# Attention and routed FFN on eight cores: order of values, tanh, norm and statistics in the step schedule

## What was changed

Seven edits. TensorE's values follow the scores of a double step directly, ahead of the fills, except in the first double step of a unit. The tanh runs 7 steps after its FFN group instead of 4, and h 6 instead of 5. In rows 1 to 3 the statistics are a first pass over x (tile every 6 steps), finished once for 16 tiles; x is then read again for router product and norm (every 10 steps). The reciprocal root starts from the half-negated variance and has three operations a round in place of four. In row 0 the transposes of tiles 8 to 15 are emptied by VectorE, router products go two a step from step 13, and scaling and store follow them. Routing of later rows is 18 steps later, the first FFN due times 6, the budget 1.02 instead of 1.012. Some waits of VectorE on its own earlier operations go.

```diff
-        f0, f1 = 84, N - WIN - 30
+        f0, f1 = 90, N - WIN - 30
@@ streams: order of the gathers' transposes
         for i in range(len(ff) - 20, 0, -20):
+            if ff[i][0].a == 0:
+                continue
...
     def route_slot(self, r):
-        return 86 if r == 0 else (r - 1) * self.ROW + 428
+        return 92 if r == 0 else (r - 1) * self.ROW + 446
...
-            part = [Group("tr", 0, t, 0, 8, 1, ev="a") for t in range(4 * j, 4 * j + 4)]
+            part = [Group("tr", 0, t, 0, 8, 1, ev="a" if j < 2 else "v") for t in range(4 * j, 4 * j + 4)]
...
-        bud = total * 1.012 / self.N
+        bud = total * 1.02 / self.N
...
-    def ln_slot(rr, b):
-        return (rr - 1) * plan.ROW + 64 + 34 * b
+    def ln_slot(rr, t):
+        return (rr - 1) * plan.ROW + 70 + 6 * t
+
+    def norm_slot(rr, t):
+        return (rr - 1) * plan.ROW + 178 + 10 * t
...
-        dvq[t].append(("dot", 0, t))
-        poq[t + 1].append(("base", 0, t))
-        spq[t + 14].append(("xw", 0, t))
-    dvq[ST].append(("score", 0, 0))
+        dvq[13 + t // 2].append(("dot", 0, t))
+        poq[14 + t // 2].append(("base", 0, t))
+        spq[18 + t // 2].append(("xw", 0, t))
+    dvq[22].append(("score", 0, 0))
     for rr in range(1, R):
...
+        for t in range(ST):
+            s0 = ln_slot(rr, t)
+            spq[max(0, s0 - 9)].append(("x", rr, t))
+            dvq[s0].append(("stat", rr, t))
+            s0 = norm_slot(rr, t)
+            spq[s0 - 7].append(("x", rr, ST + t))
+            dvq[s0].append(("dot", rr, t))
+            acq[s0 + 2].append(("xn", rr, t))
+            poq[s0 + 2].append(("base", rr, t))
+            spq[s0 + 4].append(("xs", rr, t))
+            spq[s0 + 6].append(("xw", rr, t))
+        dvq[ln_slot(rr, ST - 1) + 2].append(("fin", rr, 0))
+        dvq[norm_slot(rr, ST - 1) + 2].append(("score", rr, 0))
...
-        poq[g.s1 + 2].append(("send", g, 0))
+        poq[g.s1 + 3].append(("send", g, 0))
...
-    f1_at = {lag: collections.defaultdict(list) for lag in (2, 3, 4, 5)}
+    f1_at = {lag: collections.defaultdict(list) for lag in (2, 3, 7, 6)}
@@ tensor_program
-            first = True
+            first = s % ST == 0
@@ scalar_program
-            for g in f1_at[4][s]:
+            for g in f1_at[7][s]:
@@ vector_program: fin
-                ch(v.tensor_mul(na_b, r_sb[:, two], r_sb[:, two]))
-                ch(v.tensor_mul(na_b, na_b, ve_b))
-                ch(v.tensor_scalar(na_b, na_b, -0.5, 1.5, ALU.mult, ALU.add))
-                ch(v.tensor_mul(r_sb[:, two], r_sb[:, two], na_b))
+                ch(v.tensor_mul(na, r_sb[:, two], r_sb[:, two]))
+                ch(v.tensor_mul(na, na, hn))
+                ch(v.scalar_tensor_tensor(r_sb[:, two], na, 1.5, r_sb[:, two], ALU.add, ALU.mult))
...
-            for g in f1_at[5][s]:
+            for g in f1_at[6][s]:
```

More of the change, by code:

```diff
@@ L13 @@
 U32 = mybir.dt.uint32
-I32 = mybir.dt.int32
 AF = mybir.ActivationFunctionType
@@ L114, in streams @@
                         qk.append(Group(kd, r, p, j, 8, 4, lo + (hi - lo) * (i + 1) / 8,
-                                        w + 1 if r or p > 1 else 22))
+                                        w + 1 if r or p > 1 else 24))
             for j in range(4):
@@ L304, in build_program @@
              "wq", "wk", "wv", "wo", "wqc", "wkc", "wvc", "woc", "wqb", "wkb", "wvb", "wob", "sq", "z", "th", "h",
-             "fin", "dot", "xn", "bs", "ones", "st", "srow", "sbc", "rkh", "gt", "gl",
+             "fin", "stat", "dot", "xn", "bs", "ones", "st", "srow", "sbc", "rkh", "gt", "gl",
              "comb", "cs", "cr", "idx"]
@@ L345, in build_program @@
     st_sb, mv_sb = sb("st_sb", [128, 4, 2, 6]), sb("mv_sb", [128, ST, 2])
-    ve_sb, na_sb = sb("ve_sb", [128, 4]), sb("na_sb", [128, 4])
+    hn_sb, na_sb = sb("hn_sb", [128, ST]), sb("na_sb", [128, ST])
     r_sb, nmr_sb, r1p_sb, dot_sb = (sb(n, [128, ST]) for n in ("r_sb", "nmr_sb", "r1p_sb", "dot_sb"))
@@ L354, in build_program, with x_there @@
     idx_u, idx2_u = sb("idx_u", [128, 2, NMS], U32), sb("idx2_u", [128, 2, NMS, 2], U32)
-    rc_sb, sh_sb = sb("rc_sb", [128, 2, 4]), sb("sh_sb", [128, 4], I32)
+    rc_sb, sh_sb = sb("rc_sb", [128, 2, 4]), sb("sh_sb", [128, ST], U32)
     def x_tile(rr, t):
         return x0_sb[:, t, :] if rr == 0 and t < 14 else x_sb[:, t % 2, :]
-    def x_there(eng, rr, t):
+    def x_there(eng, rr, t, again):
         if rr == 0:
@@ L364, in x_there @@
         else:
-            eng.wait_ge(sems[f"xa_{t % 2}"], 16 * (8 * (rr - 1) + t // 2 + 1))
+            eng.wait_ge(sems[f"xa_{t % 2}"], 16 * (16 * (rr - 1) + 8 * again + t // 2 + 1))
     def xn_place(rr, t):
@@ L379, in fins @@
     def fins(rr, t):
-        return t // 4 + 1 if rr == 0 else 4 + 8 * (rr - 1) + t // 2 + 1
+        return t // 4 + 1 if rr == 0 else 4 + rr
     ps_s = [est.enter_context(nc.psum_tensor(f"ps_s{k}", [128, 2 * QCH], F32)) for k in range(2)]
@@ L478, in build_program @@
             spq[t - 3].append(("xs", 0, t))
-        dvq[t].append(("dot", 0, t))
-        poq[t + 1].append(("base", 0, t))
-        spq[t + 14].append(("xw", 0, t))
-    dvq[ST].append(("score", 0, 0))
+        dvq[13 + t // 2].append(("dot", 0, t))
+        poq[14 + t // 2].append(("base", 0, t))
+        spq[18 + t // 2].append(("xw", 0, t))
+    dvq[22].append(("score", 0, 0))
     for rr in range(1, R):
[L484 to L496, removed]
+        for t in range(ST):
[11 more added lines that the diff above has]
+        dvq[norm_slot(rr, ST - 1) + 2].append(("score", rr, 0))
     for rr in range(R):
-        s0 = ST + 1 if rr == 0 else ln_slot(rr, ST // 2 - 1) + 12
+        s0 = 23 if rr == 0 else norm_slot(rr, ST - 1) + 5
         every = 1 if rr == 0 else 2
@@ L502, in build_program @@
         spq[s0 + 4].append(("sbc", rr, 0))
-        acq[s0 + 3].append(("gate", rr, 0))
+        acq[s0 + 5].append(("gate", rr, 0))
         for hf in range(2):
@@ L566, in build_program @@
         if g.kind == "tr":
-            spq[max(s, ln_slot(g.r, ST // 2 - 1) + 16)].append(("xt", g, i))
+            spq[max(s, norm_slot(g.r, ST - 1) + 16)].append(("xt", g, i))
         else:
@@ L604, in x_in @@
                 return
+            again, t = divmod(t, ST)
             if rr == 1 and t < 2:
                 row0_gone(sp)
-            sp.wait_ge(sems[f"xw_{t % 2}"], 16 * (8 * (rr - 1) + t // 2))
+            if again or t >= 2:
+                sp.wait_ge(sems["stat"], ST * rr + (ST if again else t - 1))
+            if again or t < 2:
+                sp.wait_ge(sems[f"xw_{t % 2}"], 16 * (8 * (rr - 1) + again * (t // 2)))
             eng.dma_start(out=x_tile(rr, t), in_=x_hbm[rr, t * 128:(t + 1) * 128, :]
@@ L1007, in xn @@
             act.wait_ge(sems["fin"], fins(rr, t))
+            x_there(act, rr, t, 1)
             act.wait_ge(sems[f"xs_{i}"], 16 * n)
@@ L1027, in chunk @@
         def chunk(j):
+            mine = [t for t in range(4 * j, 4 * j + 4) if at["tr", 0, t, 0].ev == "a"]
             for t in range(4 * j, 4 * j + 4):
                 xn(0, t)
-                if t % 4:
+                if t - 1 in mine:
                     empty(at["tr", 0, t - 1, 0])
-            empty(at["tr", 0, 4 * j + 3, 0])
+            if 4 * j + 3 in mine:
+                empty(at["tr", 0, 4 * j + 3, 0])
             for kd in "kq":
@@ L1067, in stat @@
         def stat(rr, t):
-            x_there(ve, rr, t)
+            x_there(ve, rr, t, 0)
             for hf in range(2):
                 ch(v.bn_stats(st_sb[:, t % 4, hf, :], x_tile(rr, t)[:, hf * 512:(hf + 1) * 512]))
+            after()
+            v.bn_aggr(mv_sb[:, t, :], st_sb[:, t % 4].rearrange("p a c -> p (a c)")
+                      ).then_inc(sems["stat"], 1)
         def fin(rr, t):
-            w = 4 if rr == 0 else 2
+            w = 4 if rr == 0 else ST
+            ve.wait_ge(sems["stat"], T(rr, t + w))
             two = slice(t, t + w)
-            ve_b, na_b, sh_b = ve_sb[:, 0:w], na_sb[:, 0:w], sh_sb[:, 0:w]
-            for i in range(t, t + w):
-                ch(v.bn_aggr(mv_sb[:, i, :], st_sb[:, i % 4].rearrange("p a c -> p (a c)")))
+            hn, na, sh = hn_sb[:, 0:w], na_sb[:, 0:w], sh_sb[:, 0:w]
             mean, var = (mv_sb[:, two, k:k + 1].rearrange("p t c -> p (t c)") for k in range(2))
[L1080 to L1083, removed]
+            ch(v.tensor_scalar(hn, var, -0.5, -0.5e-5, ALU.mult, ALU.add))
+            ch(v.tensor_single_scalar(sh, hn.bitcast(U32), 1, ALU.logical_shift_right))
+            ch(v.tensor_scalar(r_sb[:, two].bitcast(U32), sh, -1.0, 2667010527.0, ALU.mult, ALU.add))
             for _ in range(3):
-                ch(v.tensor_mul(na_b, r_sb[:, two], r_sb[:, two]))
-                ch(v.tensor_mul(na_b, na_b, ve_b))
-                ch(v.tensor_scalar(na_b, na_b, -0.5, 1.5, ALU.mult, ALU.add))
-                ch(v.tensor_mul(r_sb[:, two], r_sb[:, two], na_b))
+                ch(v.tensor_mul(na, r_sb[:, two], r_sb[:, two]))
```

(21 more changed lines are left out.)

## The computation

```python
xn = layernorm(x)                                   # x: 32 x 2048 x 1024, fp32
q, k, v = (xn @ w.T + b for w, b in qkv)            # 16 heads of 64
attn = softmax(q @ k.T / 8) @ v                     # over all 2048 keys
scores = xn @ w_router                              # router
top, idx = top_k(scores, 1024)                      # half of the tokens
h = gelu_tanh(xn[idx] @ W1 + b1)                    # 1024 -> 4096
upd = sigmoid(top)[:, None] * (h @ W2 + b2)
return x + (attn @ wo.T + bo) + xn.at[idx].add(upd)   # per batch row
```

## The kernel as it stood

| | before |
|---|---|
| median of the runs | 3880.48 us |
| profiled execution, its own time | 3880.2 us |
| its span, slowest core | 3878.6 us |
| spans of the 8 cores | 3826.1 to 3878.6 us |
| TensorE busy | 3232.1 us (83%) |
| ScalarE busy | 2212.9 us (57%) |
| VectorE busy | 1764.2 us (45%) |
| GpSimd busy | 757.8 us (20%) |
| mean granted TensorE clock, slowest core | 0.946 |
| HBM read, written | 415.96 MB, 142.77 MB |

### Its profile

How to read it: one execution, slowest core, us unless ns; L and a number is a source line. 1 busy time by engine, 2 the same in 40 slices (tenths; PEclk the granted TensorE clock), 3 DMA queues, 4 the chain that set the end, 5 groups by cost and what they waited for, 6 DMA issues and landing times.

```text
span 3878.6 us, 87340 instructions; the slowest of 8 cores (3826.1 to 3878.6 us)
## 1 busy us (share of the span) xinstructions
PE 3232.1 (83%) x33024; PEld 1932.3 (50%) x33024; DVE 1764.2 (45%) x3633; ACT 2212.9 (57%) x2397; POOL 757.8 (20%) x670
## 2 busy tenths in 40 slices
PE   4566877787798889878889888988889998989898
PEld 2334444544455455454555545554445655555543
DVE  4655345466334354455533445455533424252422
ACT  4344555555555656555556656665555666666663
POOL 0323122213101112121301212121320112121212
PEclk8778999999899999999899999999999999999999
DMA  5549766443534646555344655745454354545357
GB/s 160 159 114 206 164 176 183 142 126 107 157 87 113 165 126 191 155 140 148 92 121 114 160 151 144 202 139 133 127 133 112 106 139 118 145 125 137 98 116 132
DMA packets 246295, 539.23 MB, mean 139 GB/s; under 512 B 28224, under 2 KB 103680, under 8 KB 244992
## 3 DMA queue, kind: packets, MB, share of 16 engines
q1 hardware_dynamic: 205664, 449.09, 38.2%
q0 software_dynamic: 40224, 84.56, 14.6%
HBM read 415.96 MB, written 142.77 MB: 144 GB/s over the span
## 4 chain that ended last, share of the span: by engine, by line
PE 65%; DVE 12%; issue 8%; DMA 7%; ACT 6%; another core or an unknown queue 1%; POOL 0%; DVEq 0%; ACTq 0%; SPq 0%; POOLq 0%
PE ps_s L881 12%; PE ps_f L932 11%; PE ps_f L958 10%; PE ps_a L899 10%; PE ps_f L949 9%; PE ps_f L941 5%; ACT ex_sb L1043 5%; PE ps_f L976 5%; DVE t_sb L1258 2%; DMA w_sb<-w_d 2%; DMA xb_sb<-xn_d 1%; DVE st_sb L1070 1%; DVE y_sb L1193 1%; DMA w_sb<-w1r 1%; PE ps_t L925 1%
## 5 line engine op out<-in xcount | busy, mean ns | idle before, releaser
L1043 ACT ACTIVATE ex_sb<-ps_s 128x1024 bf16<-128x1024 f32 x2048 | 1984.3, 1019 | 1079.1 <-PE ps_s L881 1029.0
L881 PE MATMUL ps_s<-q_T,k_T 64*128 64x512 bf16 x4096 | 680.7, 392 | 287.2 <-ACT ex_sb L1043 279.6
L899 PEld LDWEIGHTS ps_a<-v_sb,ex_sb 128*128 128x128 bf16 x16384 | 657.7, 99 | 185.8 <-issue 44.8
L899 PE MATMUL ps_a<-v_sb,ex_sb 128*128 128x65 bf16 x16384 | 691.3, 196 | 21.6 <-DVE on_sb L1228 13.9
L949 PE MATMUL ps_f<-xg_T,w_sb 128*128 128x256 bf16 x4096 | 535.4, 281 | 46.5 <-DVE y_sb L1195 13.2
L958 PE MATMUL ps_f<-w_sb,h_sb 128*128 128x512 bf16 x2048 | 505.6, 387 | 24.7 <-DMA w_sb<-w2r 11.5
L788 POOL TENSOR_TENSOR t_sb<-y_sb 128x512 f32<-128x512 f32 x256 | 305.1, 1192 | 990.9 <-DVE y_sb L1195 987.5
L949 PEld LDWEIGHTS ps_f<-xg_T,w_sb 128*128 128x128 bf16 x4096 | 387.1, 100 | 203.6 <-issue 142.4
L1049 ACT ACTIVATE t_sb<-t_sb 128x512 f32<-128x512 f32 x256 | 161.2, 630 | 423.2 <-DVE t_sb L1258 419.7
L881 PEld LDWEIGHTS ps_s<-q_T,k_T 64*128 64x128 bf16 x4096 | 146.5, 94 | 410.4 <-issue 354.6
L958 PEld LDWEIGHTS ps_f<-w_sb,h_sb 128*128 128x128 bf16 x2048 | 181.0, 99 | 325.7 <-issue 156.4
(11 more groups left out here) (87 smaller groups left out, 2213.8 us busy)
## 6 DMA issues: line engine op xcount, KB each, us to landing
w_sb<-w_d SPq DMA_DIRECT2D x480, 512.0 KB
x_sb<-x SPq DMA_DIRECT2D x64, 512.0 KB, 17.8
out<-x_sb SPq DMA_DIRECT2D x64, 512.0 KB, 7.8
out<-ost POOLq DMA_DIRECT2D x128, 256.0 KB, 4.9
oT_sb<-o_d SPq DMA_DIRECT2D x56, 512.0 KB, 4.9
xn_d<-xb_sb SPq DMA_DIRECT2D x64, 256.0 KB, 4.5
o_d<-os_sb SPq DMA_DIRECT2D x128, 128.0 KB
w_d<-w_sb SPq DMA_DIRECT2D x32, 512.0 KB, 7.5
```

What stands on the lines that cost most here:

```text
L881: mm = eng.matmul(ps_s[s % 2][:, hd * QCH:(hd + 1) * QCH], k_T[64 * hd:64 * hd + 64, p % 2, kt * 128:(kt + 1) * 128], q_T[64 * hd:64 * hd ...
L899: mm = eng.matmul(ps_a[:, hd, qt * 65:(qt + 1) * 65], ex_sb[:, s % EXR, hd * QCH + qt * 128:hd * QCH + (qt + 1) * 128], v_sb[:, p // 2 % 2 ...
L1043: eng.activation(ex_sb[:, s % EXR, :], ps_s[s % 2][:, :], AF.Exp, scale=0.125).then_inc(sems["ex"], 1)
```

## On the chip

The kernel now needs 7.5% less time.

The kernel after takes 3581.68 us (median of 4 runs, 3579.07 to 3600.56) against 3882.02 us before: a ratio of 0.9251, 95% interval 0.9201 to 0.9302, so 300 us less. In a later set of runs on one chip it was 3586.54 us against 3883.76 us, ratio 0.924 (0.9175 to 0.9304). An execution in which the cores of a whole die show a lower granted clock than in the kernel's other executions is left out of every ratio, and out of a median only where that is called one of the undisturbed executions.

A forecast was written before the change was run, and what follows sets the result against it. The prediction took TensorE, busy for 83% of the span, to bound the kernel over most of it. Its sum was 3880 - 135 (queue) - 30 (row 0's beginning) - 10 (values) = 3705 us, range 3620 to 3795.

The forecast's parts named there:

- The term for this queue: ScalarE's in-order queue ahead of TensorE's scores: later tanh and earlier statistics cut the waiting for exponentials, saving 135 us.
- some 100 were to stay: Scores' wait for exponentials: of 279.6 us some 100 stay, as 256 tanhs each delay an exponential, and norms do too.
- only three quarters were counted: Scores' wait: of the 180 us left, three quarters, 135 us, as fills then meet bank and VectorE waits sooner.
- values behind the scores: TensorE's double steps: same TensorE time, more time for a unit's division, under 15 us; 10 in the sum.
- Row 0's beginning: Start of row 0: value weights asked for before the scaling, some 25 us, and evictions moved off ScalarE, 5 more.
- The second reading of x: Transfers of x: a second reading adds transfers where queues are half idle, costing nothing.
- The rival: VectorE waits about 1 us for each of 256 later tanhs, giving the gain back, some 3890 us; chance of slower 0.05.

## Review

### Why the prediction got the direction right and the size wrong

The main cause of the 300 us is ScalarE's in-order queue. Before, a tanh stood in it whose input, a product of VectorE, was finished 1.5 us after the exponential ahead of it had ended (mean), and the exponentials behind it had to wait with it; TensorE's scores waited for those. Of the 282 us that TensorE idled ahead of scores (mean of the eight cores), 208 us lay behind such a wait. With the tanh and the operation after it (h) run later, and nothing else changed but one buffer wait that this needs, the kernel goes from 3889.56 to 3729.55 us (ratio 0.9569, 0.9511 to 0.9628) and these 208 us are gone; with the early tanh put back into the changed kernel it takes 3793.25 instead of 3581.68 us. The second cause is the same queue: norms that stood in front of unfinished statistics. With these put back in pairs of tiles, the changed kernel takes 3650.86 instead of 3586.54 us, and 69 us of idle time ahead of scores lie behind a norm's wait, in place of none.

Point by point:

- The forecast said that TensorE bounds the kernel and loses its time ahead of the scores, waiting for exponentials that stand behind a tanh. Right: that idle time fell from 287.2 to 41.6 us, and the median double step (two steps, with eight FFN-down matmuls as fills) stayed at 2.86 us.
- The term for this queue, 135 us, is the step that failed: it was mis-sized. The waits of a tanh and of the statistics brought 160 us (tanh alone) and 64 us (statistics in a first pass), 224 us together. Two steps of its working made it too small.
  - Of 279.6 us of waiting some 100 were to stay, as each tanh would delay an exponential by up to half a microsecond of its own 630 ns, and norms too. But 37.8 us stay, and of the idle time ahead of scores only 19 us (mean of the cores) lie behind a tanh or norm that did not itself wait. Such an operation mostly fits into time in which ScalarE would wait for scores anyway, which is 1237.4 us in all.
  - Of the 180 us left only three quarters were counted, since fills would meet their bank and VectorE would make them wait sooner. With the tanh alone 177 us less of idle time gave 160 us, nine tenths.
- The norms had no term of their own. Their wait was 61.9 us on ScalarE before, and with the tanh out of the way it grew to 87.8 us, before the first pass removed it.
- The clock had no term either. The time in which TensorE was granted 1.2 in place of 2.4 GHz fell from 388 to 232 us (mean of the cores), which by the spacing of matmuls at either level (427 and 216 ns) gave back some 50 us, an estimate. The tanh alone did not change it (393 us); with the statistics back in pairs it is 293 us. So part of the 64 us came that way, and the 56 us of idle time that went with them did not come back one for one.
- The forecast said that values behind the scores cost TensorE the same time and only give a unit's division more time, under 15 us. Right for TensorE's undisturbed pace, wrong as an account of the edit. Alone it made the kernel 103 us slower (3992.71 us, ratio 1.0266), as fills that come later end their FFN group later and the early tanh waits 540.0 us in place of 423.2; the clock has its part in the 103 us, with 490 us at the lower level, some 50 us by the same estimate. With the late tanh it is worth 10 to 40 us. The forecast took the edits as terms that add up, and these two do not.
- Row 0's beginning was to save 25 us by asking for the value weights earlier, and 5 by moving evictions. The mechanism was right, as the weights start to arrive at 105.28 instead of 137.21 us, but the size was not: with the old beginning put back 12 us are lost at exponential 128, and 9 us in time, inside the noise of that run.
- The second reading of x was to cost nothing: 25 MB more were read (441.12 against 415.96 MB), and the kernel with one reading is the slower one. Its cost by itself was not tried.
- The rival was VectorE's h waiting for the later tanh about 1 us each. The wait is there, 131.4 us over 256 or half a microsecond each, but nothing shows it reaching TensorE: the double steps filled with FFN-up matmuls fell from 3.43 to 3.12 us in the mean, already with the tanh alone.

The parts that were run sum to 160 + 64 + 9 + 10 to 40, or 243 to 273 us of 300, where such a sum is rough, as two of the parts do not add up. Where the rest lies is open. Not tried were the budget, the later slots, and VectorE's shorter arithmetic and fewer waits on itself.

The profile's view of the queue agrees with the Trainium skill, page "Perfetto Trace Analysis", section "Per-instruction lifecycle: what the profiler-reported window actually captures": it says that ScalarE, VectorE and GpSimd take their instructions strictly in order. The trace agrees: ScalarE idled 423.2 us in front of tanhs and started no exponential that stood behind one meanwhile, and with the tanh and h run later this idle time was 0.2 us.

The same section says that the end of a TensorE instruction in a profile is estimated, not observed. No run here shows how far that estimate is off. TensorE's busy time for the same 33024 matmuls is 3232.1 us before and 3152.3 us after, and these 80 us less are not saved work: the mean of the eight cores fell by 62 us, and the smaller share of the lower clock, some 50 us by the estimate above, is most of that.

### What to carry to other kernels

On an engine that works in order, look at the row of each small operation for the idle time in front of it: 57% busy says nothing if the engine stands in front of an unfinished input with the bound engine's next operation behind it. Place such an operation so late that its input is finished before the engine reaches it (here 3 steps, which turned 1.5 us too late into 3 us to spare), and count nine tenths of the bound engine's wait or more. Then compare the time at the lower clock too, as idle time does not tell it: 98 us idle ahead of scores came with 393 us at 1.2 GHz (tanh alone), 242 us with 295 us (all but the tanh). Before an edit moves work inside a step, ask which chains with a fixed lag start from that work: the same edit cost 103 us with the short lag and gained 10 to 40 us with the long one.

### What the runs showed of the hardware

TensorE's granted clock stood at 1.2 in place of 2.4 GHz for 388 us of the kernel before and 232 us of the kernel after (mean of the eight cores). The median spacing of the FFN-down matmuls, 512 columns each, was 427 ns at the lower level and 216 ns at the higher.

Values between scores and fills, or behind the fills, make no difference to TensorE's own pace: 2.86 us per double step with eight 512-column fills either way (median, in the kernel after and in the same kernel with the values last). But the busy time of the weight loads differs, 1783.6 us in the kernel after and 1903.4 us in the same kernel with the values last, so that figure moved by 120 us with the order of the work and no change of pace to show for it.
